# A four-layer graph network on one core: the order of the fourth layer's product stage and of the first row of maxima in the third

## The chip, the cores and the metric

The kernel runs on 1 core of one Trainium2 chip. The metric is the device time of one launch in microseconds (us), lower is better. The kernel before was timed in three runs: median 3102.18 us (3093.28 to 3103.3).

## The reference

The input x is 8 batches of 1024 nodes with 128 features; adj is one 1024 x 1024 0/1 matrix for all batches. Four layers follow each other, each as x = x + layer(relu(layernorm(x))). All are attention over the graph. The two that the change touches:

```python
# third layer: 8 heads of 16 features, softmax over the neighbours
q, k, v = jnp.split(jnp.einsum('fnc,ck->fnk', x, w_qkv), 3, axis=-1)
scores = jnp.einsum('fnhd,fmhd->fhnm', q, k) / jnp.sqrt(D)
attn = jax.nn.softmax(jnp.where(mask, scores, -1e9), axis=-1)
t = jnp.einsum('fhnm,fmhd->fnhd', attn, v).reshape(F, N, C)
# ... residual, layernorm, feed-forward, layernorm

# fourth layer: one head
h = jnp.matmul(x, W)
s1 = jnp.einsum('bnf,f->bn', h, a1)
s2 = jnp.einsum('bnf,f->bn', h, a2)
e = leaky_relu(s1[:, :, None] + s2[:, None, :], 0.2)
attention = softmax(where(adj[None] > 0, e, -9e15), axis=-1)
return elu(jnp.matmul(attention, h))
```

The first layer is attention with 4 heads and chunked softmax sums, the second graph attention with 8 heads.

## The kernel before

Everything stays in on-chip memory; one batch is worked at a time, in a hardware loop over the first seven batches (`batch(b, False)`) and once more for the last (`batch(b, True)`). Nodes are tiled as 8 tiles of 128. Each engine has its instructions written out in order by hand; engines wait for each other by semaphores (the `Signal` objects), and nothing is reordered by a planner. PSUM has 8 banks of 512 float32 columns, `ps[:, bank, :]`.

**Overlap of batches.** At the end of batch b the start of batch b+1 is prepared: VectorE takes the layernorm sums of the next input (`early_ln`, L776), GpSimd the inverse root (`early_root`, L433), VectorE the shift (`early_coef`, L788), ScalarE the normalised tiles (`early_norm`, L535). TensorE then turns them (`early_turn`, L1189, into banks 6 and 7), ScalarE copies them to hT (L541), TensorE makes the value rows in banks 4 and 5 (L1199) and two projections in banks 0 to 3 (L1210), and VectorE and ScalarE take them out (`early_values`, L793; `early_high_parts`, L546).

**Fourth layer.** hT holds the turned, normalised input, copied out by ScalarE at L568 in two halves. TensorE multiplies it tile by tile with w3cat, which is W with two columns more (for s1 and s2), into banks 0 to 2 (call at L1572, matmul in the helper's line L1254). VectorE copies out v3 and sd (L883 to L890), takes the maximum of s2 over its 8 values a partition (L923); TensorE turns that column, VectorE takes the maximum of the row, TensorE spreads it over the partitions (L1264 to L1269), and VectorE makes the bias and the arguments of the exponentials (L929 to L934). Meanwhile TensorE makes the s1 row for all partitions, a product with a broadcast column (L1343, matmul in L1244), ScalarE cuts and exponentiates it (L678, L681). A sum of v3 over all nodes (`csum`, L1577) is for nodes without neighbours; it enters the accumulators by a product with a single row of weights (L1587). Then VectorE makes one map for each of the 8 key tiles (L1141), and TensorE adds its product with the weighted values vf3 to 8 accumulators in banks 4 to 7 (L1593, 8 matmuls a key tile, two passes each in float32). VectorE inverts the denominators (L1145) and scales (L1148), and ScalarE and GpSimd finish with the elu and the residual. In a batch that is not the last, early_turn and early_projections stand on TensorE's queue ahead of the accumulators' first product.

**Third layer.** For each of 8 heads TensorE makes 16 natural score products (128 queries x 512 keys; `natural_scores(k)`, L1439, k counts over all heads, so k = 0 to 15 is head 0) and VectorE takes the masked maximum of each (`row_max(k)`, L1044), with banks 6 and 7 in turn: product k waits for the maximum of k-2. When a head's 16 maxima are there, TensorE turns them into a row (`max_row`, L1462, 8 transposes at L1469), VectorE writes it behind the stacked queries (`row_out`, L1055), and then the transposed scores of the head can start (`scores2`, L1472), with ScalarE's sigmoid behind them (L661) and the products with the values (L1489). In head 0 the natural products read `parts`; in the others they read stacks that DMAs write: head 1's is sent by ScalarE's queue after `parts_ready` (L647 to L650), the others by SyncE's. The order at the start, on TensorE, is: products 0 to 17, `max_row(0)`, products 18 and 19, `scores2(0)` in two halves, products 20 to 23, then a loop over 64 key tiles in which products 24 and up are placed ahead of the scores. VectorE has `row_out(0)` behind maximum 17. `keep_warm` (L1224) issues idle matmuls in the layernorm pauses.

Of the kernel before, what the change touches and what calls it, by code (L numbers as in the profile page):

```python
# [21 lines left out]
ALU = mybir.AluOpType  # L22
ACT = mybir.ActivationFunctionType
AX = mybir.AxisListType

P = 128
NT = 8
# [72 lines left out]
def program(nc, x, adj, w, out, B):  # L100
    with ExitStack() as ctx:
# [64 lines left out]
        dmx = sb("dmx", [P, 1])  # L166
# [90 lines left out]
        top1 = signal("top1", 1)  # L257
        top1T = signal("top1T", 1)
        top_diag = signal("top_diag", 2)
        top_ps = signal("top_ps", 2)  # L260
# [261 lines left out]
        def _(act):  # L522
# [18 lines left out]
            def early_turn_out(b, ahead):  # L541
                for half in range(2):
                    act.wait_ge(turned.sem, turned.next(b, ahead, half + 1))
                    actT.by(act.copy(hT[:, half * HALF:(half + 1) * HALF], ps[:, 6 + half, :]))

            def early_high_parts(b, ahead):  # L546
                for u in range(2):
                    act.wait_ge(qk_ps.sem, qk_ps.next(b, ahead, u + 1))
                    part_h.by(act.activation(qk0[:, u, :].rearrange("p (a n) -> p a n", a=2),
                                             ps[:, 2 * u:2 * u + 2, :], ACT.Identity, bias=bcol[:, u:u + 1]))  # L550

            def batch(b, last):
# [94 lines left out]
                act.wait_ge(parts_ready.sem, parts_ready.at(b, 2))  # L647
                for t, pair in enumerate(TERMS2):
                    for side in range(2):
                        copy_stack(act, 1, t, DH1, side, pair[side], DH1, 1)  # L650
# [51 lines left out]
        def _(ve):  # L702
# [90 lines left out]
            def early_values(b, ahead):  # L793
# [4 lines left out]
                    v0[:, :, :, :], ps[:, 4:6, :].rearrange("p a (t h f) -> p (a t) h f", h=H0, f=DH0), bv,  # L798
                    ALU.add))

            def batch(b, last):
# [81 lines left out]
                def gat_out_of_psum(nh, v, cat):  # L883

                    for g in range(3):
                        k = min(3, NT - 3 * g)
                        acc = ps[:, g, 0:k * cat].rearrange("p (t c) -> p t c", c=cat)
                        ve.tensor_copy(v[:, 3 * g:3 * g + k, :], acc[:, :, 0:D])
                        ins = ve.tensor_copy(sd[:, 3 * g:3 * g + k, 0:2 * nh], acc[:, :, D:D + 2 * nh])
                    lin_out.by(ins)  # L890

# [27 lines left out]
                def factors3():  # L919

                    ve.wait_ge(lin_out.sem, lin_out.at(b, 2))
                    d = sd[:, :, 1:2]
                    top1.by(ve.tensor_reduce(dmx[:, 0:1], d.rearrange("p t h -> p h t"), AX.X, ALU.max))  # L923
                    ve.wait_ge(top1T.sem, top1T.at(b, 1))
                    link(ve.tensor_reduce(dmc[0:1, :], ps[0:1, 6, 0:P], AX.X, ALU.max))
                    top_diag.by(ve.tensor_scalar(dmdiag[0:1, 0:1], ident[0:1, 0:1], dmc[0:1, 0:1], None,
                                                 ALU.mult))
                    ve.wait_ge(top_ps.sem, top_ps.at(b, 2))
                    link(ve.tensor_copy(dmax[:, 0:1], ps[:, 7, 0:1]))  # L929
                    link(ve.tensor_scalar(bias3[:, 0:1], dmax[:, 0:1], SLOPE - 1.0, GTOP, ALU.mult, ALU.add))  # L930
                    link(ve.tensor_scalar(arg[:, 0, :, 0:1], d, dmax[:, 0:1], SHIFT, ALU.subtract, ALU.add))
# [3 lines left out]
                                                   -SLOPE * SHIFT, None, ALU.add))  # L935

# [146 lines left out]
                for k in range(2 * NT + 2):  # L1083
                    row_max(k)
# [553 lines left out]
```

## Time and profile before

| | |
|---|---|
| median of three runs | 3102.18 us |
| the profiled execution's own time | 3102.21 us |
| its span, first to last instruction | 3100.4 us |
| mean granted clock of TensorE | 0.929 |
| busy share | PE 85%, PEld 35%, DVE 73%, ACT 51%, POOL 50% |
| matmuls of the third layer's natural products (L1448) | 353.2 us, 896 of them |
| VectorE's maxima (L1050) | 358.0 and 330.4 us, 512 each |
| values of the third layer (L1501) | 279.1 us |

PE is TensorE's matmuls, PEld its weight loads (they overlap), DVE VectorE, ACT ScalarE, POOL GpSimd, SP SyncE; ACTq and SPq are the DMA queues of two of them. The granted clock is a share of 2.4 GHz; in each stretch it is 1.0 or 0.5. A row's bracket tells how long the engine was idle before it and what ended that.

### The profile page before, as it was taken

How to read it: one execution, taken by the hardware profiler on the slowest of the kernel's cores; microseconds unless marked ns; L12 is line 12 of the kernel's file. 1: busy time of each engine (PE TensorE's matmuls, PEld its weight loads, DVE VectorE, ACT ScalarE, POOL GpSimd, SP SyncE). 2: the span in 40 equal slices, each digit the busy share in tenths (PEclk: the TensorE clock that was granted, in tenths of full speed). 3: DMA queues.
4: the chain of work that ended last, by engine and by line, in shares of the span. 5: the costliest groups of instructions: out<-in, count | busy, mean ns of one | idle time of the engine just before them, and what ended most of it. 6: DMA issues, size and time to landing. Idle time of an engine off the chain costs nothing.

```text
span 3100.4 us, 48803 instructions
## 1 busy us (share of the span) xinstructions
PE 2623.8 (85%) x15413; PEld 1092.0 (35%) x15413; DVE 2261.0 (73%) x6636; ACT 1568.6 (51%) x1685; POOL 1554.0 (50%) x786
## 2 busy tenths in 40 slices
PE   2888978889888898888988898887988879888897
PEld 1233352333533234332343323433334333433334
DVE  4786768777587866868758686686866868668775
ACT  0573625745357553565445554454644646357361
POOL 1464715656246562556525565254743547346471
PEclk9998999989899898989999899898999989999898
DMA  2021000210002100101002010020100210002100
GB/s 82 1 55 38 5 2 14 48 42 1 8 10 47 42 1 8 40 18 40 1 8 48 17 33 1 8 55 19 24 1 8 55 24 19 1 8 48 35 8 8
DMA packets 55358, 72.29 MB, mean 23 GB/s; under 512 B 15472, under 2 KB 34544, under 8 KB 55088
## 3 DMA queue, kind: packets, MB, share of 16 engines
q1 hardware_dynamic: 52016, 65.78, 9.2%
q10 hardware_dynamic: 3072, 3.15, 0.5%
q8 instruction: 140, 2.29, 0.3%
q14 instruction: 130, 1.06, 0.1%
HBM read 10.03 MB, written 4.19 MB: 5 GB/s over the span
## 4 chain that ended last, share of the span: by engine, by line
issue 37%; POOL 29%; PE 21%; DVE 6%; ACT 5%; POOLq 0%; ACTq 0%; DVEq 0%; DMA 0%
POOL maps L500 15%; PE ps L1593 4%; POOL parts L482 4%; PE ps L1296 3%; POOL maps L482 3%; PE ps L1306 3%; PE ps L1282 2%; ACT maps L587 2%; PE ps L1244 2%; POOL rstd L450 2%; POOL hn L482 2%; PE ps L1332 1%; PE ps L1220 1%; DVE maps L967 1%; PE ps L1210 1%
## 5 line engine op out<-in xcount | busy, mean ns | idle before, releaser
L500 POOL TENSOR_TENSOR maps<-maps,mask_t 128x1024 f32<-128x1024 f32 x304 | 643.3, 2134 | 235.6 <-ACT maps L661 234.9
L661 ACT ACTIVATE maps<-ps,bias 128x1024 f32<-128x1024 f32 x512 | 565.2, 1113 | 342.8 <-PE ps L1481 251.1
L1029 DVE SCALAR_TENSOR_TENSOR maps<-ps,ew,mask_t 128x1024 f32<-128x1024 f32 x336 | 405.8, 1273 | 34.3 <-PE ps L1349 34.3
L1050 DVE CUSTOM_DVE_ANT_0 junk<-ps,block_n,mhalf 128x512 bf16<-128x512 f32 x512 | 358.0, 747 | 59.2 <-issue 58.2
L1448 PE MATMUL ps<-arena 96*128 96x512 bf16 x896 | 353.2, 400 | 55.7 <-DMA arena<-parts 29.2
L1050 DVE CUSTOM_DVE_ANT_0 junk<-ps,block_n 128x512 bf16<-128x512 f32 x512 | 330.4, 687 | 59.1 <-issue 57.8
L967 DVE SCALAR_TENSOR_TENSOR maps<-ps,nlim_t 128x1024 f32<-128x1024 f32 x256 | 298.2, 1205 | 89.2 <-PE ps L1282 89.1
L1481 PE MATMUL ps<-arena 97*128 97x512 bf16 x1024 | 348.7, 386 | 0.0
L587 ACT ACTIVATE maps<-maps 128x1024 f32<-128x1024 f32 x256 | 268.3, 1056 | 150.4 <-DVE maps L967 146.3
L1229 PE MATMUL ps<-block_t,ident_b 128*128 128x512 bf16 x984 | 237.9, 393 | 87.1 <-DVE mv L838 87.1
L450 POOL TENSOR_TENSOR rstd<-mv,neg_half 128x4 f32<-128x4 f32 x96 | 95.6, 1010 | 419.0 <-DVE mv L838 419.0
L1501 PE MATMUL ps<-maps,v 128*32 128x512 f32 x2048 | 279.1, 603 | 0.0
L1374 PE MATMUL ps<-maps,arena 128*32 128x512 f32 x1600 | 219.3, 648 | 43.3 <-POOL maps L482 22.1
L1448 PEld LDWEIGHTS ps<-arena 96*128 96x128 bf16 x896 | 87.0, 97 | 412.1 <-DVE mneg L1050 173.5
L1282 PE MATMUL ps<-parts 32*128 32x512 f32 x1024 | 202.0, 680 | 24.6 <-DVE maps L967 12.4
L482 POOL TENSOR_TENSOR parts<-parts,mask_t 128x1024 f32<-128x1024 f32 x88 | 186.8, 2141 | 28.1 <-ACT parts L633 28.1
L1296 PE MATMUL ps<-maps,pick 128*32 128x512 f32 x1024 | 143.6, 634 | 53.2 <-ACT maps L587 53.2
L559 ACT ACTIVATE hn<-xr,shift,rstd 128x128 f32<-128x128 f32 x72 | 32.9, 489 | 295.1 <-DVE shift L848 292.8
L1229 PEld LDWEIGHTS ps<-block_t,ident_b 128*128 128x128 bf16 x984 | 94.1, 100 | 219.3 <-DVE mv L838 110.7
L509 POOL TENSOR_TENSOR xr<-xr,arena 128x1024 f32<-128x1024 f32 x8 | 18.8, 2351 | 297.2 <-ACT arena L689 297.2
L1484 PE MATMUL ps<-block_t,neg_ident_b 128*128 128x512 bf16 x416 | 162.6, 391 | 0.0
L482 POOL TENSOR_TENSOR maps<-maps,mask_t 128x1024 f32<-128x1024 f32 x64 | 135.7, 2141 | 10.0 <-ACT maps L633 10.0
(254 smaller groups left out, 4360.9 us busy)
## 6 DMA issues: line engine op xcount, KB each, us to landing
arena<-gsum SPq DMA_DIRECT2D x56, 512.0 KB, 5.4
arena<-parts SPq DMA_DIRECT2D x672, 32.0 KB, 2.0
maps<-in_adj SPq DMA_DIRECT2D x1, 4096.0 KB, 12.9
xin<-in_x SPq DMA_DIRECT2D x8, 512.0 KB, 3.9
out_x<-xr SPq DMA_DIRECT2D x8, 512.0 KB, 3.2
arena<-parts ACTq DMA_DIRECT2D x96, 32.0 KB, 2.0
wqkv<-in_L_gnn_w_qkv SPq DMA_DIRECT2D x1, 192.0 KB, 4.8
ffn<-in_L_gnn_w SPq DMA_DIRECT2D x2, 64.0 KB, 3.4
```

Source lines behind the costliest of these rows:

```text
L482: cut1_ready.by(gp.tensor_tensor(tile, tile, mask_t[:, 2 * (n % 4) + odd, :], ALU.mult))
L500: gated.by(gp.tensor_tensor(tile, tile, mask_t[:, n % NT, :], ALU.mult))
L587: p0_ready.by(act.activation(maps[:, n % 8, :], maps[:, n % 8, :], ACT.Exp, scale=-CLIP))
L661: p2_ready.by(act.activation(maps[:, n % 8, :].rearrange("p (a n) -> p a n", a=2), ps[:, 2 * (n % 2):2 * (n % 2) + 2, :], ACT.Sigmoid, bia ...
L967: clip_ready.by(ve.scalar_tensor_tensor(maps[:, n % 8, :].rearrange("p (a n) -> p a n", a=2), ps[:, 2 * pair:2 * pair + 2, :], 1.0, nlim_t ...
L1029: made1_ready.by(ve.scalar_tensor_tensor(made1[:, 2 * (k % RING1) + odd, :], ps[:, 2 * (h % 2):2 * (h % 2) + 2, :].rearrange("p a n -> p ( ...
L1050: nat_used.by(ve.tensor_tensor_reduce(junk[:, k % 3, :], ps[:, 6 + k % 2, :], block_n[:, it, half * HALF:(half + 1) * HALF], -1.0, half_mi ...
L1229: pe.matmul(ps[:, 0, :], ident_b[:, :], block_t[:, 0, 0:HALF], start=True, stop=True)
L1282: ins = pe.matmul(ps[:, h, :], qk0[rows, 1, c * P:(c + 1) * P], qk0[rows, 0, half * HALF:(half + 1) * HALF], start=True, stop=True)
L1448: ins = pe.matmul(ps[:, 6 + k % 2, :], stq[0:K2, h, rows], stk[0:K2, h, cols], start=True, stop=True)
L1481: ins = pe.matmul(ps[:, 2 * (n % 2) + half, :], stk[0:K2 + 1, h, jt * P:(jt + 1) * P], stq[0:K2 + 1, h, cols], start=True, stop=not blocked)
L1501: ins = pe.matmul(ps[c:c + 32, 4 + h % 2, :], v2[:, jt + odd, h, :], maps[:, (2 * m + odd) % 8, half * HALF:(half + 1) * HALF], start=(m % ...
```

## The change

Fourth layer:

- The maximum of s2 is no longer taken from sd and carried across: TensorE multiplies hT with the s2 column of w3cat, broadcast over 128 columns, into banks 2 and 3, so that every partition holds all 1024 values, and VectorE reduces them at once. The s1 row goes into banks 0 and 1 right behind, and then the rows with w3cat into banks 5 to 7.
- VectorE makes bias3, then copies sd and makes the arguments, and only then copies v3; early_coef comes behind all this. The weighted values now come ahead of the csum copy. ScalarE caps and exponentiates the s1 row first, then makes the weights, and then the early norms.
- The accumulators lie in banks 5, 6 and 7 (three, three and two tiles), csum in bank 4. early_turn stands behind key tile 1 (banks 2 and 3), the value rows behind tile 2 (banks 0 and 1), the projections behind tiles 4 and 6. early_values stands behind all eight maps.
- The inversion and the scaling are split 6 + 2 tiles.

Third layer: `max_row(0)` and `row_out(0)` stand behind product 15, and products 16 to 23 all behind `scores2(0)`. ScalarE issues those of head 1's stack copies that don't read the third part before it waits for `parts_ready`, the two others after it.

```diff
                 norm(2)
                 turn_out(hT, 10 + H1, 5)
-                if not last:
-                    early_norm(b, 1)
-                act.wait_ge(args_ready.sem, args_ready.at(b, 2))
-                weights.by(act.activation(ew[:, 0:2, :, 0:1], arg[:, 0:2, :, 0:1], ACT.Exp))
+                act.wait_ge(bias3_ready.sem, bias3_ready.at(b, 1))
                 act.wait_ge(rows_ps.sem, rows_ps.at(b, 3))
                 capped3.by(act.activation(gam3.rearrange("p (a n) -> p a n", a=2), ps[:, 0:2, :], ACT.Relu,
                                           bias=bias3[:, 0:1], scale=SLOPE - 1.0))
                 act.wait_ge(capped3.sem, capped3.at(b, 1))
                 gam3_ready.by(act.activation(gam3, gam3, ACT.Exp, bias=bias3[:, 1:2], scale=-1.0))
+                act.wait_ge(args_ready.sem, args_ready.at(b, 2))
+                weights.by(act.activation(ew[:, 0:2, :, 0:1], arg[:, 0:2, :, 0:1], ACT.Exp))
                 if not last:
+                    early_norm(b, 1)
                     early_turn_out(b, 1)
...
                 def factors3():
-                    ve.wait_ge(lin_out.sem, lin_out.at(b, 2))
-                    d = sd[:, :, 1:2]
-                    top1.by(ve.tensor_reduce(dmx[:, 0:1], d.rearrange("p t h -> p h t"), AX.X, ALU.max))
-                    ve.wait_ge(top1T.sem, top1T.at(b, 1))
-                    link(ve.tensor_reduce(dmc[0:1, :], ps[0:1, 6, 0:P], AX.X, ALU.max))
...
+                    ve.wait_ge(drow3_ps.sem, drow3_ps.at(b, 1))
+                    link(ve.tensor_reduce(dmax[:, 0:1], ps[:, 2:4, :], AX.XY, ALU.max))
+                    bias3_ready.by(ve.tensor_scalar(bias3[:, 0:1], dmax[:, 0:1], SLOPE - 1.0, GTOP, ALU.mult, ALU.add))
+                    ve.wait_ge(lin_ps.sem, lin_ps.at(b, IN3_PS + 1))
+                    for tiles, acc in banks3:
+                        ins = ve.tensor_copy(sd[:, tiles, 0:2], acc[:, :, D:D + 2])
+                    link(ins)
...
+                    for tiles, acc in banks3:
+                        ins = ve.tensor_copy(v3[:, tiles, 0, 0:D], acc[:, :, 0:D])
+                    lin_out.by(ins)
...
-                for k in range(2 * NT + 2):
+                for k in range(2 * NT):
                     row_max(k)
                 row_out(0)
-                for k in range(2 * NT + 2, 2 * NT + LEAD):
+                for k in range(2 * NT, 2 * NT + LEAD):
                     row_max(k)
...
                 if not last:
                     early_ln(b, 1)
+                factors3()
+                if not last:
                     early_coef(b, 1)
-                ve.wait_ge(lin_ps.sem, lin_ps.at(b, IN3_PS + 1))
-                gat_out_of_psum(1, v3[:, :, 0, 0:D], D + 2)
-                factors3()
...
                 for jt in range(NT):
-                    if jt == 2 and not last:
-                        early_values(b, 1)
                     step3_ready.by(ve.scalar_tensor_tensor(maps[:, jt, :], gam3, ew[:, 1, jt, 0:1], mask_t[:, jt, :],
+                if not last:
+                    early_values(b, 1)
...
                 max_row(0)
-                for k in range(2 * NT + 2, 2 * NT + 4):
-                    natural_scores(k)
...
                 scores2(0, 0)
                 scores2(0, 1)
-                for k in range(2 * NT + 4, 2 * NT + LEAD):
+                for k in range(2 * NT, 2 * NT + LEAD):
                     natural_scores(k)
...
-                lin_ps.by(rows_of(hT, w3cat[:, :], 0, D + 2, 3, turned_out(5)))
+                turned_out(5)(0)
+                turned_out(5)(1)
+                drow3_ps.by(project(2, w3cat[:, D + 1:D + 2].broadcast_to([P, P])))
+                rows_ps.by(project(0, w3cat[:, D:D + 1].broadcast_to([P, P])))
+                for t in range(NT):
+                    ins = pe.matmul(ps[:, 5 + t // 3, t % 3 * (D + 2):(t % 3 + 1) * (D + 2)],
+                                    hT[:, t * P:(t + 1) * P], w3cat[:, :], start=True, stop=True)
+                lin_ps.by(ins)
                 pe.wait_ge(lin_out.sem, lin_out.at(b, 2))
-                s_rows(H1, w3cat, D, 0)
-                top_across(1, 1)
...
                     for it in range(NT):
+                        ins = pe.matmul(rows3(it), maps[:, jt, it * P:(it + 1) * P], vf3[:, jt, :],
                                         start=False, stop=(jt == NT - 1), skip_group_check=True)
+                    if not last:
+                        if jt == 1:
+                            early_turn(b, 1)
+                        elif jt == 2:
+                            early_value_rows(b, 1)
+                        elif jt == 4:
+                            early_projection(b, 1, 0)
+                        elif jt == 6:
+                            early_projection(b, 1, 1)
```

## Rows read from the trace of the kernel before

**Rows 1.** The page, chain of waits: shares of the span by engine and line.

```profile
issue 37%; POOL 29%; PE 21%; DVE 6%; ACT 5%; POOLq 0%; ACTq 0%; DVEq 0%; DMA 0%
```

**Rows 2.** Stretches from L568 to L1145, batches 1, 3, 8, sum of all.

```profile
core 0: us, PE busy (x) PEld busy (x) DVE busy (x) ACT busy (x) POOL busy (x), PEclk, DMA share, GB/s
420.11:456.13 36.02, 30.16 (x210) 25.28 (x209) 16.74 (x39) 8.75 (x15) 1.64 (x1) 0.95 0.01 1
...
1176.90:1212.44 35.54, 30.52 (x213) 24.77 (x211) 16.50 (x38) 8.76 (x16) 1.64 (x1) 0.94 0.01 1
...
3060.57:3088.30 27.73, 24.36 (x181) 21.79 (x179) 14.18 (x24) 2.38 (x4) 0.00 (x0) 0.92 0.00 1
sum 286.44, PE 244.85 PEld 201.60 DVE 130.79 ACT 63.77 POOL 11.45; mean PE 30.61 PEld 25.20 DVE 16.35 ACT 7.97 POOL 1.43
```

**Rows 3.** Order of time, batch 3, fourth layer: start, length, engine, line, idle before.

```profile
1179.73 0.17 DVE L790 SCALAR_TENSOR_TENSOR early_shift<-early_mv,early_rstd 128x8 f32<-128x8 f32 x1 [1.75 <-POOL early_rstd L435]
1179.82 0.56 DVE L888 COPY v<-ps 128x384 f32<-128x384 f32 x1
...
1181.44 3.38 PE L1244 MATMUL ps<-hT,w3cat 128*128 128x512 f32 x4 [2.73 <-DVE sd L889]
...
1185.84 1.93 PE L1577 MATMUL ps<-v,ones 128*1 128x129 f32 x16
...
1187.71 1.10 PE L1192 MATMUL ps<-ident,hn 128*128 128x128 f32 x8
...
1188.29 1.15 ACT L681 ACTIVATE bufd<-bufd,bias 128x1024 f32<-128x1024 f32 x1
...
1190.45 2.05 PE L1199 MATMUL ps<-wT,hT 128*128 128x128 f32 x16 [1.64 <-ACT hT L544]
...
1192.34 3.60 PE L1210 MATMUL ps<-hT,wT 128*128 128x512 f32 x8
...
1193.68 7.25 DVE L1141 SCALAR_TENSOR_TENSOR maps<-bufd,ew,mask_t 128x1024 f32<-128x1024 f32 x6
...
1195.87 2.05 PE L1587 MATMUL ps<-csum,empty_row 1*128 1x129 f32 x16
...
1197.84 14.56 PE L1593 MATMUL ps<-gsum,maps 128*128 128x129 f32 x128
```

**Rows 4.** Stretch inside the four passes of L1244, batch 3.

```profile
1182.00:1183.00 1.00, 1.00 (x2) 0.33 (x1) 0.00 (x0) 1.00 (x3) 0.00 (x0) 0.50 0.00 0
```

**Rows 5.** Order of time, batch 3, start of the third layer's scores.

```profile
1024.76 0.75 DVE L1050 CUSTOM_DVE_ANT_0 junk<-ps,block_n,mhalf 128x512 bf16<-128x512 f32 x1
...
1027.68 1.03 PE L1448 MATMUL ps<-arena 96*128 96x512 bf16 x2 [2.97 <-DMA arena<-parts]
...
1028.64 1.01 PE L1469 MATMUL ps<-ident_b,mneg 128*1 128x128 bf16 x8
...
1029.69 0.70 DVE L1058 COPY arena<-ps 1x1024 bf16<-1x1024 bf16 x1
...
1030.53 0.59 PE L1481 MATMUL ps<-arena 97*128 97x512 bf16 x1
...
1035.03 0.61 PE L1448 MATMUL ps<-arena 96*128 96x512 bf16 x1 [0.18 <-DVE mhalf L1050]
```

**Rows 6.** Stretches from product 16 to L1103, batches 2 and 4.

```profile
648.41:769.02 120.61, 116.97 (x652) 39.05 (x653) 91.78 (x373) 70.85 (x65) 82.43 (x39) 0.94 0.08 18
...
1407.94:1526.05 118.11, 113.67 (x652) 38.21 (x653) 91.31 (x372) 70.87 (x65) 82.36 (x39) 0.98 0.08 18
```

**Rows 7.** Line L902, all 8: least, median and greatest ns, first and last start.

```profile
L902 DVE TENSOR_REDUCE dmc<-ps x8: 1224/1225/1226, 167.3 to 2812.1; 128x1 f32<-128x1024 f32 x8
```

**Rows 8.** Order of time, last batch, the copy of csum3.

```profile
3069.23 0.28 DVE L1133 COPY csum<-ps 1x129 f32<-1x129 f32 x1 [0.83 <-PE ps L1577]
```

**Rows 9.** Order of time, batch 4: product 15's maximum (VectorE), product 24 (TensorE).

```profile
1403.52 0.75 DVE L1050 CUSTOM_DVE_ANT_0 junk<-ps,block_n,mhalf 128x512 bf16<-128x512 f32 x1
...
1415.12 0.39 PE L1448 MATMUL ps<-arena 96*128 96x512 bf16 x1 [0.23 <-DVE mhalf L1050]
```

**Rows 10.** Stretch behind the first scores, batch 4.

```profile
1412.00:1416.00 4.00, 2.97 (x11) 0.88 (x10) 2.96 (x16) 1.14 (x2) 0.00 (x0) 0.88 0.24 53
```

More of the change, by code:

```diff
@@ L543, in early_turn_out @@
                     act.wait_ge(turned.sem, turned.next(b, ahead, half + 1))
-                    actT.by(act.copy(hT[:, half * HALF:(half + 1) * HALF], ps[:, 6 + half, :]))
+                    actT.by(act.copy(hT[:, half * HALF:(half + 1) * HALF], ps[:, 2 + half, :]))
             def early_high_parts(b, ahead):
@@ L646, in batch @@
                                     ps[:, 4:6, :].rearrange("p a (t h f) -> p (a t) h f", h=H1, f=DH1)))
[L647 to L650, printed above, removed]
+                for low in range(2):
+                    if low:
+                        act.wait_ge(parts_ready.sem, parts_ready.at(b, 2))
+                    else:
+                        act.wait_ge(part_h.sem, part_h.at(b, 4))
+                        act.wait_ge(mid_ready.sem, mid_ready.at(b, 2))
+                    for t, pair in enumerate(TERMS2):
+                        for side in range(2):
+                            if (pair[side] == 2) == bool(low):
+                                copy_stack(act, 1, t, DH1, side, pair[side], DH1, 1)
                 act.activation(act_tick[0:1, 0:1], neg_half[0:1, 0:1], ACT.Sigmoid)
@@ L1146, in batch @@
-                for g in range(2):
-                    after(inverse)
-                    elu_ready.by(ve.tensor_tensor(
-                        out3[:, g * HALF:(g + 1) * HALF].rearrange("p (a t f) -> p a t f", a=2, f=D),
-                        acc3[:, 2 * g:2 * g + 2, :, 0:D],
-                        rden[:, g * HT:(g + 1) * HT].rearrange("p (a t) -> p a t", a=2).unsqueeze(3).broadcast_to(
-                            [P, 2, 2, D]), ALU.mult))
+                pair3 = ps[:, 5:7, 0:3 * F3].rearrange("p a (t f) -> p a t f", f=F3)
@@ new lines, in batch @@
+                rest3 = ps[:, 7, 0:2 * F3].rearrange("p (t f) -> p t f", f=F3)
+                r6, r2 = rden[:, 0:6].rearrange("p (a t) -> p a t", a=2), rden[:, 6:8]
+                first = mark(ve.reciprocal(r6, pair3[:, :, :, D]))
+                second = mark(ve.reciprocal(r2, rest3[:, :, D]))
+                after(first)
+                elu_ready.by(ve.tensor_tensor(
+                    out3[:, 0:6 * D].rearrange("p (a t f) -> p a t f", a=2, f=D), pair3[:, :, :, 0:D],
+                    r6.unsqueeze(3).broadcast_to([P, 2, 3, D]), ALU.mult))
@@ L1153, in batch @@
+                after(second)
+                elu_ready.by(ve.tensor_tensor(
+                    out3[:, 6 * D:8 * D].rearrange("p (t f) -> p t f", f=D), rest3[:, :, 0:D],
+                    r2.unsqueeze(2).broadcast_to([P, 2, D]), ALU.mult))
                 assert chain[0] == dve.per, ("DVE_CHAIN", chain[0])
@@ L1522, in batch @@
                 v_ps.by(rows_of(hT, wqkv[:, 2 * D:3 * D], 4, D, 4))
-                for k in range(2, 2 * NT + 2):
+                for k in range(2, 2 * NT):
                     natural_scores(k)
```

90 lines of the change are left out of this document (34 added, 56 removed).

## The prediction

> **What bounds the kernel now.** The page's chain of waits comes first: it passes from engine to engine, with no line over 15% [rows 1]. So a share of busy time says nothing here, and each edit is worth what the end of its own stage moves. Two stages are touched in each of the 8 batches. I read the fourth layer by stretches, from the second half of hT (the end of L568) to the inversion L1145, then both stages in order of time.
>
> Fourth layer. The stretch takes 36.02 us in the first batch, 35.54 in the third, 27.73 in the last (which has no next batch to prepare), 286.44 over all eight, so 36.96 as the mean of the first seven [rows 2]. In order of time the reader is to see two parts [rows 3]. The first ends at 1190.45, 13.55 us after hT: VectorE stands in early_coef until GpSimd's root comes (1.75 idle), copies v3, and only then TensorE makes rows and carries the maximum across. From 1190.45 to 1212.4 TensorE never stops: next value rows 1.89, next projections 3.53, the one-row product of csum3 1.97, key tiles 14.56. VectorE's maps run ahead of it, so this part is TensorE's.
>
> The clock is the other thing to see. After VectorE's copies (TensorE idle for 2.73) the four passes of L1244 took 3.38 us, at a granted clock of 0.50, the 1.2 GHz level [rows 3, 4]. The mean clock of the stretches shown is 0.92 to 0.95 [rows 2]. A pass of 512 columns costs 0.43 at 2.4 GHz (3.53 for eight) and 0.85 at 1.2.
>
> Third layer. Product 15's maximum ends at 1025.51; products 16 and 17 then wait 2.97 for a DMA, the stack that ACT's queue sent; the transposes of the first row of maxima wait behind them, the row goes out at 1029.69, and the first scores start at 1030.53 [rows 5]. From product 16 to the end the stage takes 118.11 to 118.13 us in five batches, 120.54 and 120.61 in two, 117.58 in the last; the mean clock, 0.98 or 0.94, is all that differs (one batch of each form shown) [rows 6].
>
> **The change, part by part.** The sum goes against the profiled execution's own 3102.2 us (span 3100.4), the median of the runs to the first decimal.
>
> (a) Fourth layer, first part. A is the end of the second hT half. Removed: the wait for the root ahead of the copies, one tiny transpose, one tiny product and three small VectorE steps. Added: a product of 512 x 2 columns with the d column spread, and a maximum over 1024 PSUM columns, whose twin L902 takes 1.225 [rows 7]. After: d product A+0.06 to 1.8; maximum to 3.1; bias3 to 3.4. s rows to 3.5, v rows (16 passes, 1.89 as L1199 takes before L1210 starts) to 5.4. ACT caps by 4.7 and its exp (L681, 1.15) ends at 5.9. VectorE makes three copies of sd and three argument steps by 6.5 (0.18 each, as L790 with 0.17), and copies v3 to 7.9 (L888 0.56 for three tiles, so 1.4 for eight) [rows 3]. csum product 1.93, to 9.85; copy 0.28, to 10.15. ACT computes the early norms under this, from A+8.1; they are wanted at A+15.8, so anything up to 7.7 is hidden, and beyond that their excess is the cost.
>
> (b) Second part: one-row product 1.97, from A+10.2 to 12.2. Then the key tiles 14.56, with the turn (L1192, 1.0), value rows (1.9) and projections (3.5) between them: 21.0 more, A+33.2. First map: VectorE starts it behind csum_out, A+10.2, ends at 11.4, one each 1.22 later, while TensorE takes 1.82 a tile, so no wait. early_values now stands behind all eight maps and ends by A+22; the projection that needs its banks comes at A+27. ACT's copy of the turned halves lies under key tile 2 (1.82); past that it would be paid in full. Without loss of clock the stage thus ends at A+33.2. Without loss the old one ends at about 34.4 (its first batch took 36.02, of which 1.6 is a stretch of key tiles at 1.2 GHz). The gain is 1.1.
>
> The old mean is 36.96, so 2.6 a batch is clock and what follows from it. What does the new order lose? It still idles 2.5 us for VectorE's copies (A+5.4 to 7.9) and then runs the csum product and the one-row product, so I take the same 2.6. Bounds: nothing lost, 33.2; or csum doubled (1.9), the one-row product doubled (1.9) and a third stretch of 1.2 GHz over key tiles (1.7), 38.7. Taken: 35.9, a gain of 1.05 x 7 = 7.4; bounds +26 to -12.
>
> (c) The last batch has no root wait, so it loses: its old csum_out was ready 8.94 after hT (3060.57 to 3069.51), now 10.2 [rows 2, 8], and one stretch of slow clock more is likelier. Taken: 1.7 slower; bounds 0 to 3.5. Two reciprocals for one and the split elu: 0.1 a batch; the set-up's extra wait for v_ready, under 1.0. Taken together: 0.5.
>
> (d) Third layer. Counted from product 15's maximum: transposes 0.05 to 1.1, row_out to 1.8, first scores 1.9 to 3.6 (four bf16 passes of 512 at half clock, 0.43 each), product 16's maximum starts at 4.3 and each takes some 0.7 (0.75 with its start overlapped) [rows 5]. Product 24, which opens the steady loop, then starts at about 9.0. ACT's stack is ahead of that: ten of its twelve issues no longer wait for parts_ready, and even where they land now (2.97 after product 15) they are earlier than the first scores end. Before, product 24 came 9.5 after product 15's maximum in batch 3, but 10.85 in batch 4 [rows 5, 9]. Batch 3's pattern holds in two batches (+0.5 each), batch 4's in five (+1.85 each); in the last batch the stack landed early and I reckon 1.2 lost. Sum: 9.0 gained.
>
> (e) What speaks against it. Products 18 and 19, 1.03 us of TensorE's work, used to fill row_out. In batch 4 the clock rose right behind the first scores, to a mean of 0.88 over 1412 to 1416 [rows 10]. Moved behind the scores, the products leave TensorE idle during row_out, and then run at VectorE's 0.69 each: 0.43 of work in each 0.69. So I expect the 1.2 GHz level to last into the steady loop in all batches, not in two. The price of that is read from the two stretches: 120.61 - 118.11 = 2.5 [rows 6]. I take 2.0 in each batch, 16, against the 5 that two batches pay now: 11 lost. (d) and (e) together: 2 lost. Bounds: nothing of (e), 9 + 5 = 14 gained; twice (e), 18 lost.
>
> Sum: -7.4 + 1.7 + 0.5 + 2.0 = -3.2, so 3099.
>
> A rule stands against (b)'s loss. The row: after 2.73 us of waiting for VectorE's copies the clock was 0.50 [rows 4]. The Trainium skill, "TensorE: Matmul & The Clock Gate", section "Loop structure matters more than you think", says that a VectorE copy out of PSUM between bursts of matmuls doesn't break the warmth. By it (b) would lose nothing and rival 1 would be the forecast; this trace disagrees at that place.
>
> **Rivals.** Rival 1, the gap costs no clock. The new gap is 2.5, the old one 2.73, and in the first batch the mean clock of the stretch was 0.95 in spite of it [rows 2]. Every batch then ends near A+33.2: 3.7 x 7 = 26 gained instead of 7.4, last batch even: 3102 - 26 + 0.5 + 2 = 3079; with a part of it, 3084. Against it: the csum and one-row products follow the gap.
>
> Rival 2, slower: the third layer's thin products. The place is products 16 to 23, run one by one behind the first scores. If TensorE is too idle there for the clock to rise until well into the steady loop, and this in every batch, it costs 2.5 and up to twice that. It decides from about 3.6 us a batch, where (d), (a) and (b) are used up and 9.3 more lost: 3102 - 7.4 + 2.2 - 9 + 5 x 8 - 5 = 3123. For it: two batches already show the long form. Against it: the steady loop is dense and ends the slow stretch by itself.
>
> Rival 3, the third layer's edit does nothing: the scores start earlier and wait for the same product 24. Then (d) and (e) are 0, 3097, inside the forecast.
>
> **How the numbers follow.** A change under 0.3% (9.3 us) can't be told from none here. Forecast with rival 3: 0.47, own range 3092 to 3110. Rival 1: 0.28. Rival 2: 0.20. Something else, either side: 0.05. Faster 0.31, same 0.47, slower 0.22. The range 3077 to 3122 takes both rivals nearly whole and leaves out some 2 in 10.
>
> **What would show it.** L1593's end from hT: 35.9 as a mean right; 33 to 34 is rival 1; over 37 refutes (b). The d product should start within 0.1 of hT and cap by A+4.7. csum at half clock after its gap in about half of the batches. In the third layer the first sigmoid should come 3 to 4 us earlier, product 24 only 0.5 to 2, and the clock over the ten us behind it be 0.5 for some 3 to 5 us in each batch; if the stretch from product 16 on takes as long as before, (e) is wrong. Wrong altogether: a stage I hold untouched (first or second layer) moving by more than 1 us a batch.

## The result: slower by 1.2%, and where the profile puts it

The changed kernel takes 3138.11 us (median of 4 runs, 3136.76 to 3139.64) against 3102.74 for the kernel before on the same chip (4 runs, 3093.28 to 3106.09). The ratio is 1.0121, with a 95% interval of 1.0101 to 1.0141. Forecast was 3099, in a range of 3077 to 3122: the result lies outside it, 16 us above the upper end.

The profiled execution took 3136.76 us, its span 3135.0 us (before 3100.4), and the mean granted clock fell from 0.929 to 0.912. The chain of waits of the page is nearly the one before [rows 1], and still says nothing of the place:

```profile
issue 38%; POOL 29%; PE 23%; DVE 5%; ACT 5%; POOLq 0%; ACTq 0%; DVEq 0%
```

So I cut both traces at the same instructions in each batch and summed the parts over eight batches (us):

| part | before | after | difference |
|---|---|---|---|
| set-up, to the first batch | 83.4 | 82.6 | -0.8 |
| first and second layer | 1357.3 | 1360.0 | +2.7 |
| third layer, from the sum of h to L1103 | 1113.3 | 1119.3 | +6.0 |
| normalisation, L1103 to the end of hT | 226.0 | 229.6 | +3.7 |
| fourth layer, hT to the reciprocal | 286.5 | 309.7 | +23.2 |

Together +34.8, the difference of the spans (34.6) to 0.2; what is left out, mainly the end of each batch behind the reciprocal, is 33.9 before and 33.8 after. Two thirds of it stand in the fourth layer. These are its stretches in the changed kernel, in the form of [rows 2]; the columns are the stretch and its length, each engine's busy time, the granted clock (PEclk) and the DMA share and rate:

```profile
420.19:459.69 39.50, 36.69 (x216) 29.89 (x216) 16.89 (x35) 8.98 (x16) 1.64 (x1) 0.82 0.00 1
802.57:842.03 39.46, 36.66 (x216) 29.86 (x216) 16.90 (x35) 8.98 (x15) 1.64 (x1) 0.82 0.00 1
1184.90:1224.34 39.44, 36.63 (x216) 29.85 (x216) 16.90 (x35) 8.98 (x16) 1.64 (x1) 0.82 0.01 1
...
3089.45:3122.87 33.42, 30.52 (x184) 25.68 (x184) 14.60 (x22) 2.50 (x4) 0.00 (x0) 0.79 0.00 1
sum 309.67, PE 287.18 PEld 234.82 DVE 132.85 ACT 65.38 POOL 11.46; mean PE 35.90 PEld 29.35 DVE 16.61 ACT 8.17 POOL 1.43
```

Two things are to be seen. The granted clock is 0.82 where it was 0.94 and 0.95, and 0.79 in the last batch. And the first seven stretches are alike to 0.06 us: they begin 382.3 to 382.4 us apart, so these batches have one length. Before, the same stage took 35.54 to 38.88 in the first seven batches, and from one end of the stage to the next it was 376.2 to 379.5.

Batch 3 in order of time shows which work ran at half clock (columns as in [rows 3]; rows between these are left out):

```profile
1184.96 5.65 PE L1246 MATMUL ps<-hT,w3cat 128*128 128x512 f32 x8 [0.69 <-ACT hT L567]
1188.77 1.23 DVE L921 TENSOR_REDUCE dmax<-ps 128x1 f32<-128x1024 f32 x1 [2.79 <-PE ps L1246]
1190.64 1.11 ACT L680 ACTIVATE bufd<-ps,bias 128x1024 f32<-128x1024 f32 x1 [5.74 <-PE ps L1246]
1193.33 1.35 DVE L933 COPY v<-ps 128x384 f32<-128x384 f32 x3
1194.73 2.67 PE L1570 MATMUL ps<-v,ones 128*1 128x129 f32 x16 [2.34 <-DVE v L933]
1197.44 0.28 DVE L1135 COPY csum<-ps 1x129 f32<-1x129 f32 x1 [1.43 <-PE ps L1570]
1197.78 3.80 PE L1579 MATMUL ps<-csum,empty_row 1*128 1x129 f32 x16 [0.37 <-DVE csum L1135]
1201.51 4.75 PE L1585 MATMUL ps<-gsum,maps 128*128 128x129 f32 x21
```

And the stretches beside these rows:

```profile
1184.96:1188.40 3.44, 3.44 (x4) 1.50 (x5) 0.94 (x11) 0.00 (x0) 1.64 (x1) 0.50 0.02 5
1190.50:1192.30 1.80, 1.80 (x17) 1.70 (x15) 0.00 (x0) 1.62 (x2) 0.00 (x0) 1.00 0.00 0
1195.70:1197.40 1.70, 1.70 (x9) 0.73 (x6) 0.32 (x1) 1.70 (x5) 0.00 (x0) 0.51 0.00 0
1197.70:1201.50 3.80, 3.72 (x16) 3.51 (x16) 3.80 (x5) 0.27 (x1) 0.00 (x0) 0.50 0.00 0
1201.50:1205.90 4.40, 4.40 (x21) 4.39 (x21) 4.40 (x4) 0.00 (x0) 0.00 (x0) 0.50 0.00 0
1206.00:1224.00 18.00, 18.00 (x140) 16.09 (x140) 2.51 (x3) 3.30 (x4) 0.00 (x0) 1.00 0.01 2
```

At 1.2 GHz run the whole d product (the first four of the eight passes of L1246, 0.86 each against 0.43, so 1.7 lost; the other four are the s1 row), much of the csum product (2.67 against 1.93, 0.7 lost), the whole one-row product (3.80 against 1.97, 1.8 lost) and 4.4 us of key tiles (2.2 lost). That is 6.4 a batch. Between the s1 row and the pause the clock is full, and so it is for the rest.

The third layer after the change, around its first scores in batch 3 (in order of time, then stretches):

```profile
1032.83 0.75 DVE L1049 CUSTOM_DVE_ANT_0 junk<-ps,block_n,mhalf 128x512 bf16<-128x512 f32 x1
...
1033.64 1.01 PE L1459 MATMUL ps<-ident_b,mneg 128*1 128x128 bf16 x8 [0.86 <-DVE mneg L1049]
...
1034.69 0.70 DVE L1057 COPY arena<-ps 1x1024 bf16<-1x1024 bf16 x1 [1.10 <-PE ps L1459]
...
1035.54 0.59 PE L1471 MATMUL ps<-arena 97*128 97x512 bf16 x1 [0.88 <-DVE arena L1057]
...
1042.93 0.61 PE L1438 MATMUL ps<-arena 96*128 96x512 bf16 x1 [0.18 <-DVE mhalf L1049]
```

```profile
1035.50:1043.60 8.10, 6.82 (x13) 1.65 (x15) 5.33 (x26) 1.11 (x1) 1.32 (x1) 0.50 0.24 52
1043.60:1049.00 5.40, 5.40 (x14) 1.81 (x13) 3.70 (x15) 2.53 (x3) 2.12 (x1) 0.50 0.24 53
1049.00:1053.00 4.00, 3.50 (x17) 1.18 (x16) 3.87 (x17) 3.18 (x4) 3.11 (x2) 1.00 0.22 49
1043.59:1156.19 112.60, 108.89 (x622) 36.73 (x630) 85.76 (x348) 69.65 (x63) 80.48 (x38) 0.98 0.07 16
```

Product 15's maximum ends at 1033.58, the scores start 2.0 later, and product 24 starts at 1042.93. The clock stays at 0.50 for 5.4 us into the steady loop. From product 24's maximum to L1103 every batch takes 112.6. Before, six batches took 110.43 to 110.46 and two 112.54 and 112.61, the two with the low clock that [rows 6] shows.

### The profile page after: what moved, and what is told of

Same layout as the page of the kernel before. It is cut to its first block, busy times and chain, and to the rows that moved or that the text cites. A ratio compares the mean times of both kernels' runs of the same rounds, so it can differ in the third digit from the quotient of the medians.

```text
span 3135.0 us, 48702 instructions
## 1 busy us (share of the span) xinstructions
PE 2683.0 (86%) x15309; PEld 1128.6 (36%) x15421; DVE 2266.9 (72%) x6620; ACT 1571.0 (50%) x1685; POOL 1555.0 (50%) x786
## 4 chain that ended last, share of the span: by engine, by line
issue 38%; POOL 29%; PE 23%; DVE 5%; ACT 5%; POOLq 0%; ACTq 0%; DVEq 0%
POOL maps L499 15%; PE ps L1585 4%; POOL parts L481 4%; PE ps L1290 3%; POOL maps L481 3%; PE ps L1300 3%; PE ps L1246 2%; PE ps L1276 2%; ACT maps L586 2%; POOL rstd L449 2%; PE ps L1222 2%; POOL hn L481 2%; DVE maps L966 1%; PE ps L1579 1%; PE ps L1326 1%
## 5 line engine op out<-in xcount | busy, mean ns | idle before, releaser
L1438 PE MATMUL ps<-arena 96*128 96x512 bf16 x896 | 367.2, 413 | 29.4 <-DVE mhalf L1049 19.0
L1471 PE MATMUL ps<-arena 97*128 97x512 bf16 x1024 | 357.8, 396 | 9.7 <-DVE arena L1057 7.0
L1491 PE MATMUL ps<-maps,v 128*32 128x512 f32 x2048 | 279.1, 603 | 0.0
L1300 PE MATMUL ps<-maps,v 128*32 128x512 f32 x1024 | 140.6, 621 | 0.0
```

What stands on the lines that cost most here:

```text
L1438: ins = pe.matmul(ps[:, 6 + k % 2, :], stq[0:K2, h, rows], stk[0:K2, h, cols], start=True, stop=True)
L1471: ins = pe.matmul(ps[:, 2 * (n % 2) + half, :], stk[0:K2 + 1, h, jt * P:(jt + 1) * P], stq[0:K2 + 1, h, cols], start=True, stop=not blocked)
L1491: ins = pe.matmul(ps[c:c + 32, 4 + h % 2, :], v2[:, jt + odd, h, :], maps[:, (2 * m + odd) % 8, half * HALF:(half + 1) * HALF], start=(m % ...
```

## The experiments

Each ratio is against the kernel before, measured beside it. "Fourth stage" is the stretch of [rows 2].

**One part at a time.** The first kernel has the fourth layer of the change and the third layer of before; the second the reverse. VectorE's order and the stack copies of ScalarE go with the lines shown.

```diff
 # e1_fourth_only: in the changed kernel, the third layer's order put back
-                for k in range(2, 2 * NT):
+                for k in range(2, 2 * NT + 2):
                     natural_scores(k)
                 max_row(0)
+                for k in range(2 * NT + 2, 2 * NT + 4):
+                    natural_scores(k)
...
 # e2_third_only: in the kernel before, the same lines the other way
```

> The third layer is as before, the fourth as changed. The changed kernel lost 35 us: by stages 23.2 in the fourth layer (309.65 against 286.46 over 8 batches), 6.0 in the third (1119.3 against 1113.3), the rest in layers the change doesn't touch. Theory 1 (the fourth layer's new order is the loser, by TensorE's clock at its start): about 3125, between 3118 and 3132, the fourth stage 38 to 39.5 us a batch. Rival (the third layer is the loser, and the fourth looks bad only since it meets the clock in a bad phase that the third sets): 3095 to 3108, the fourth stage under 37.

> The fourth layer is as before, the third as changed. Theory 1: the first scores start 4 us earlier, product 24 about 1 us earlier, and some 5 us of 1.2 GHz behind it give 2 back: 3102 to 3112. Rival (the third layer is the loser): 3125 or more.

The fourth layer alone: 3117.59 us (10 runs, 3104.91 to 3127.7) against 3102.87, ratio 1.0044 (1.0020 to 1.0068). Its stage sums to 286.8, as before: the first seven mean 36.20 (0.76 less than before), and the last takes 33.36 where it took 27.73. Its other parts are longer (first and second layer +6.9, third +3.7, normalisation +1.1). The third layer alone: 3113.44 (10 runs, 3111.91 to 3114.72), ratio 1.0023 (1.0008 to 1.0037); its own layer +8.6, the normalisation +3.1. So each part by itself is a loss, 14.7 and 10.6; together they cost 35, some 10 more than their sum. For the fourth layer alone neither expectation holds as written: the time is just under the first (3118 to 3132), but the stage is short, as the second had it (under 37). The new order by itself doesn't put the low clock at the worst place in every batch; together with the third layer's edit it did. The third layer alone came 1.4 above its 3102 to 3112, with the fourth stage (the old order there) at 36.91, as before. Three stretches of the first kernel's fourth stage:

```profile
1175.07:1212.56 37.49, 34.69 (x216) 29.00 (x216) 17.14 (x37) 8.98 (x16) 1.64 (x1) 0.86 0.01 1
1555.21:1588.06 32.85, 30.05 (x216) 25.04 (x216) 17.14 (x37) 8.98 (x15) 1.64 (x1) 1.00 0.01 1
3067.41:3100.77 33.36, 30.47 (x184) 25.67 (x184) 14.59 (x21) 2.49 (x3) 0.00 (x0) 0.79 0.00 1
```

The second row is the one to look at. The same instructions, in a batch with the clock at 1.00 throughout, take 32.85. So the new order is as short as I had worked out (33.2) when it has its clock, and the 39.46 of the full change is 6.6 us of clock and nothing else.

**What keeps the clock low in the fourth stage.** Theories: the pause in which TensorE waits for VectorE's copies of v3; or the one-row product, which keeps one of 128 rows at work. The first kernel fills the pause with nine products of 512 columns whose result nobody reads; the second makes the one-row product 128 rows tall, with zeros in the rest (both tiles are set to zero in the set-up), same passes and columns.

```diff
 # e3_filled_pause
                 lin_ps.by(ins)
+                keep_warm(9, bank=4)
                 pe.wait_ge(lin_out.sem, lin_out.at(b, 2))
```

```diff
 # e4_tall_row
-        csum3 = sb("csum3", [1, D + 1])
+        csum3 = sb("csum3", [P, D + 1])
-        empty_row = sb("empty_row", [1, N])
+        empty_row = sb("empty_row", [P, N])
-                    pe.matmul(rows3(it), empty_row[0:1, it * P:(it + 1) * P], csum3[0:1, 0:F3],
+                    pe.matmul(rows3(it), empty_row[:, it * P:(it + 1) * P], csum3[:, 0:F3],
```

> The changed kernel with 9 idle bf16 products of 512 columns on TensorE between the w3cat rows and the wait for v3 (2.3 us of pause now, about 1.95 us of filling at 2.4 GHz), into the bank that csum uses next. Theory 1 (the clock falls behind that pause): the csum product back to 1.9 us from 2.7, one of the slow stretches gone, the fourth stage 36 to 37.5 instead of 39.5: 3138 - 7 x 2.5 = about 3120. If the one-row product alone brings the clock down, only 0.7 a batch: 3133. Rival (the new order costs by itself, whatever the clock): 3138 or, with the filling in the way, up to 3150.

> The changed kernel with the one-row product made 128 rows tall: the row of nodes without neighbours and csum3 get 127 rows of zeros under them, so the same 16 passes of the same 129 columns run with 128 active rows. Theory 1 with its second half (passes with one active row leave the clock low as an idle engine does): the clock rises before the key tiles, 1.5 us of the product and 2.2 us of key tiles come back: 3138 - 8 x 3.4 = about 3111. Rival (a pass is a pass, the rows don't matter): no change, 3138.

Both theories hold, with the stage at 36.0 in both runs (36 to 37.5 expected for the first, 3.4 less than 39.5 for the second). Filled pause: 3110.11 us (10 runs, 3103.98 to 3116.42), ratio 1.0004 (0.9982 to 1.0026), fourth stage 35.99 as the mean of seven, last 30.4. Tall row: 3118.77 (7 runs, 3108.19 to 3120.49), ratio 1.0038 (1.0014 to 1.0061), stage 36.03 as the mean of seven, alike to 0.1, last 30.06; the time is 8 above the 3111 expected, since the first two layers took 7.7 more than in the changed kernel. First the filled pause, batch 3, in order of time (the csum and the one-row product at full speed, the low clock come back later, in the key tiles), then stretches of the csum product, the one-row product and the key tiles behind them:

```profile
1190.59 1.93 PE L1571 MATMUL ps<-v,ones 128*1 128x129 f32 x16 [0.40 <-DVE v L933]
1192.89 2.05 PE L1580 MATMUL ps<-csum,empty_row 1*128 1x129 f32 x16 [0.37 <-DVE csum L1135]
1194.87 5.48 PE L1586 MATMUL ps<-gsum,maps 128*128 128x129 f32 x32
```

```profile
1190.60:1192.50 1.90, 1.90 (x16) 1.24 (x16) 1.24 (x2) 1.86 (x5) 0.00 (x0) 1.00 0.00 0
1192.90:1194.80 1.90, 1.90 (x16) 1.84 (x16) 1.90 (x2) 0.92 (x3) 0.00 (x0) 1.00 0.00 0
1194.90:1197.00 2.10, 2.10 (x12) 2.10 (x12) 2.10 (x3) 0.00 (x0) 0.00 (x0) 0.58 0.00 0
```

Key tiles without any pause before them ran at 0.58: what went ahead was the one-row product. The tall row, batch 3, stretches of that product (first and second part), then the whole of the second low stretch of the stage and what follows it:

```profile
1195.10:1196.50 1.40, 1.39 (x6) 1.40 (x7) 1.40 (x2) 0.22 (x1) 0.00 (x0) 0.50 0.00 0
1196.50:1197.60 1.10, 1.10 (x12) 1.10 (x11) 1.10 (x2) 0.00 (x0) 0.00 (x0) 0.98 0.00 0
1193.15:1196.50 3.35, 2.98 (x14) 2.04 (x13) 1.94 (x4) 2.17 (x6) 0.00 (x0) 0.50 0.00 0
1196.60:1218.20 21.60, 21.60 (x171) 19.51 (x170) 9.24 (x8) 3.30 (x4) 0.00 (x0) 1.00 0.01 2
```

Here the clock rises within the product, where with one row it rose 4.4 us behind its end. Sixteen passes with one active row did for the clock as little as a pause. Since a change of any kind also moves the batch against the clock, one has to ask whether that alone did it. It did not: in batch 3 of the changed kernel and of the tall row alike the clock is low from hT to 4.0 and 4.1 us behind it and falls again at 10.8 and 10.9; with the thin product it comes back at 21.1, with the tall one at 14.3.

**Both mends with either third layer.** The next two kernels carry the filled pause and the tall row; e5_fourth_filled_tall has the third layer of before, e13_after_fill_tall the changed one.

> The fourth layer as changed, with the 9 filling products and the 128-row form of the one-row product; the third layer as before. If both losses of the fourth stage are the clock's, its stage comes to 33 to 34.5 a batch against 36.2 in the run with the fourth layer alone and 36.96 before: 3117.6 - 16 = about 3100, at best 3085. If the clock falls elsewhere instead (the stage's other pauses): 3110 or more.

> The changed kernel with the two mends of the fourth layer alone, the third as changed. Fourth stage 34.2 a batch instead of 39.5: 3138 - 41 = 3097; against 3086 for the same fourth with the old third that leaves about 10 for the third layer's part of the change. If the third's thin start matters only by the rhythm it sets: 3086 to 3090.

With the old third layer: 3086.32 us (6 runs, 3084.04 to 3093.78), ratio 0.9958 (0.9945 to 0.9971), fourth stage 34.23 and 28.72, where about 3100 was expected. With the new one: 3094.78 (10 runs, 3090.68 to 3096.82; 3097 expected), ratio 0.9967 (0.9947 to 0.9987), stage 34.7 to 34.8 and 32.66 in turn, last 26.63. The mended order of the fourth layer gains. Whether the third layer's edit, unmended, takes some of it away can't be told: the two intervals overlap. The last kernel differs from the filled pause by the tall row alone, and there its batch 3 (hT at 1178.45) has no low clock behind the first 4.4 us, where the filled pause had the clock low again from 14.7 to 18.1, over key tiles:

```profile
1182.90:1213.20 30.30, 29.53 (x221) 24.70 (x219) 15.31 (x23) 8.98 (x15) 0.00 (x0) 1.00 0.00 1
```

**The third layer's thin products.** Here one idle product stands behind each of products 17 to 23 and two behind the transposes of the first row of maxima; e9_third_filled has the changed fourth layer, e12_third_filled the old one.

```diff
                 max_row(0)
+                keep_warm(2, bank=2)
                 for k in range(2 * NT, 2 * NT + LEAD):
                     natural_scores(k)
+                    if k >= 2 * NT + 1:
+                        keep_warm(1, bank=2)
```

> The changed kernel with idle bf16 products on TensorE in the third layer's start: two behind the first row of maxima, one behind each of products 17 to 23, in the place that products 18 and 19 had. Theory (the thin stretch there keeps the clock at 1.2 GHz for 5.4 us into the steady loop): the clock rises before product 24, the stretch from maximum 24 to the end 110.4 instead of 112.6, the third layer 2 us shorter a batch: 3138 - 16 = 3122, give or take what the new rhythm does to the fourth. Rival (the steady loop's start is slow for another reason, the queue or the DMAs): 3138 or more, since filling only stands in the way.

> The fourth layer as before, the third as changed with its idle products. Third layer 137.1 a batch against 139.2 before and 140.2 with the bare change: 3113 - 24 = 3089, faster than the kernel before by 14. If the filled form gains only in the rhythm of the changed kernel: 3100 or more.

In e9_third_filled the third layer falls from 1119.3 to 1096.9 (before 1113.3), its steady part to 110.45 in all batches, at a clock of 1.00, while the fourth stage keeps its low clock (batch 3 of each):

```profile
1036.51:1146.97 110.46, 106.53 (x622) 35.94 (x630) 85.45 (x350) 69.65 (x63) 80.44 (x38) 1.00 0.08 17
1175.26:1214.43 39.17, 36.38 (x216) 29.71 (x216) 17.13 (x36) 8.98 (x15) 1.64 (x1) 0.83 0.01 1
```

3113.85 us (7 runs, 3106.96 to 3115.87), ratio 1.0028 (1.0005 to 1.0052), against 3122 expected. The edit fills two gaps at once, that around `row_out(0)` and those between the paced products, so it doesn't tell which of them kept the clock low. With the old fourth layer the third layer gains as much (1098.0), but that layer's stage grows to 37.4 to 37.7 and the whole is 3096.63 (10 runs, 3087.88 to 3111.73), ratio 0.9978 (0.9953 to 1.0004): no difference that can be told, where 3089 was expected (the profiled execution, 3088.02, is one of the shortest). What one stage gained, another gave back in part.

**All three mends.**

> The changed kernel with all three mends: idle products in the third layer's start, 9 idle products in the fourth layer's pause, the one-row product 128 rows tall. If the losses are TensorE's clock in these three places, the stages add up: third layer 137.1 a batch (139.9), fourth stage 34.2 (39.5), last batch 28.7 (33.4): 3138 - 22 - 41 = 3075, and under 3085 in any case. If the batch finds another rhythm that puts the slow stretches elsewhere: 3090 to 3110.

3069.36 us (6 runs, 3061.57 to 3074.67; 3075 expected), ratio 0.9881 (0.9848 to 0.9913): 1.2% faster than the kernel before and 2.2% faster than the changed one, by idle products and zeros alone. Batches 3 and 4 of its fourth stage, and batch 3 of its steady part:

```profile
1167.57:1202.28 34.71, 33.85 (x225) 26.56 (x225) 16.89 (x35) 8.98 (x15) 1.64 (x1) 0.94 0.01 1
1543.18:1575.84 32.66, 31.80 (x225) 25.77 (x225) 17.14 (x37) 8.99 (x15) 1.64 (x1) 1.00 0.00 1
1029.20:1139.65 110.45, 107.02 (x631) 35.94 (x630) 85.45 (x350) 69.68 (x63) 80.45 (x38) 1.00 0.08 17
```

**Are the equal batches a cause?** If the changed kernel has fallen into a rhythm in which the low clock always meets the same work, a delay put into each batch should not simply be added. Linked writes of a scratch tile on VectorE, ahead of the normalisation, lengthen each batch: four of them by 1.72 us, ten by 4.35 (the normalisation's part takes 30.42 and 33.05 instead of 28.70). The four were put into the kernel before as well.

```diff
+                for _ in range(4):
+                    link(ve.memset(pause[:, :], 0.0))
                 ln(xr, 6, 2, lambda g: after(final[g]))
```

> The changed kernel with about 1 us of nothing on VectorE (four waited-for memsets of 128x256) ahead of the fourth layer's layernorm, on the path of every batch. In the changed kernel all batches take 382.3 us and meet TensorE's slow stretches at the same places; in the kernel before they take 376.9 to 379.2 with differing places. Theory 2 (the batch has locked to a rhythm in which the slow stretches always lie worst: over the csum product, the one-row product and two key tiles): a shift of the rhythm frees it, so that the time falls although work was added, to 3115 to 3130. Rival (the new order loses the same in any rhythm): 3138 + 8 = 3146.

> The kernel before with the pause that took 1.7 us a batch in the changed one (and cost nothing there: 3137.3 against 3138.1). The absorbing rhythm is a thing of the changed kernel: here the batches have no common length, and the pause shows in full, 3103 + 8 x 1.7 = 3117. Rival (any kernel of this kind absorbs it): 3103 to 3106.

> The same with ten memsets, about 2.5 us a batch. Theory 2: the rhythm is another again, and the time is not that of the short pause plus 12: anything from 3120 to 3160, with other lengths of the fourth stage than 39.5. Rival: 3138 + 20 = 3158, the fourth stage 39.5 in every batch.

Before with the delay: 3123.23 us (10 runs, 3108.52 to 3138.03), against 3101.35, ratio 1.0060 (1.0032 to 1.0089): 10 to 28 slower for 13.8 us of added work, so it shows in full, as expected, and more than that can't be told. The changed kernel with the same delay: 3137.31 (4 runs, 3133.94 to 3138.16), ratio 1.0121 (1.0104 to 1.0138), the time without it. I had written 3115 to 3130, or 3146, and neither came. With the long delay, 34.8 us of added work: 3138.71 (4 runs, 3129.4 to 3145.18), ratio 1.0115 (1.0092 to 1.0138), inside the wide 3120 to 3160 that I had written and not 3158. The fourth stage gives most of the work back, 287.8 in sum with the short delay and 276.2 with the long one, against 309.7. (The profiled execution of the long delay is the slowest of its four, 8.3 longer than that of the changed kernel.) With the short delay (batches 3 and 8):

```profile
1183.76:1221.24 37.48, 34.68 (x216) 29.23 (x216) 16.86 (x34) 8.98 (x16) 1.64 (x1) 0.86 0.01 1
3091.59:3120.05 28.46, 25.57 (x184) 22.50 (x184) 14.60 (x22) 2.49 (x3) 0.00 (x0) 0.94 0.00 1
```

With the long one (batches 3, 4 and 6), where one program has the stage at three clocks:

```profile
1191.02:1230.28 39.26, 36.45 (x216) 29.60 (x216) 16.64 (x33) 8.98 (x16) 1.64 (x1) 0.82 0.01 1
1577.33:1611.82 34.49, 31.69 (x216) 26.68 (x216) 16.62 (x33) 8.98 (x15) 1.64 (x1) 0.95 0.01 1
2341.49:2374.34 32.85, 30.05 (x216) 25.04 (x216) 16.63 (x32) 8.98 (x15) 1.64 (x1) 1.00 0.01 1
```

**Where the next projections stand.** In e14_early_ahead the turn, value rows and projections of the next batch go back in front of the one-row product, so that dense work lies between the csum product and it.

```diff
+                if not last:
+                    early_turn(b, 1)
+                    early_value_rows(b, 1)
+                    early_projection(b, 1, 0)
+                    early_projection(b, 1, 1)
                 pe.wait_ge(csum_out.sem, csum_out.at(b, 2))
```

> The changed kernel with the next batch's turn, value rows and projections back ahead of the one-row product instead of between the key tiles (early_values again behind the second map). TensorE's work is the same; what was the gap and the thin product now has 6.4 us of dense work between csum and the one-row product. If the interleaving exposes the thin product behind a pause, this frees it: fourth stage 36 to 37 a batch instead of 39.5, 3138 - 20 = 3118. If the interleaving gains by itself (TensorE never waits for the early norms): the early turn waits 1.5 us for them, and the stage is 39 to 41.

3116.27 us (7 runs, 3110.31 to 3119.44), ratio 1.0044 (1.0029 to 1.0059). The stage takes 37.05 in each of the first seven batches (36 to 37 expected) at a clock of 0.90, and these batches 378.9. So 2.4 of the 39.46 go with the move of the projections between the key tiles, while the third layer is 5.3 longer over the eight batches (1124.5). The gain of 22 over the changed kernel is in the fourth stage, by its clock.

## Why the prediction was wrong

By its own steps, against the profiled executions (forecast -3.2, measured +34.6):

- **(a)** The front came late: the maximum started at A+3.9 instead of 1.9, the cap ended at A+6.8 (4.7), the copies of v3 at A+8.4 (6.5). That is the first failed assumption: I let the d product run at 2.4 GHz, since only the pause inside the stage was on my list, but TensorE comes into the stage from the normalisation, where it has pauses too (in batch 3 it was busy for 4.22 of the last 6.82 us), and the clock was at 0.50 when the product began.
- **(b)** This step failed, and its mis-sized term is the clock. The length without it was right (33.2; a batch with full clock took 32.85). Its loss was taken as 2.6 a batch, "the same" as before, and measured 6.6. The stage came to 39.46, where over 37 was to refute the step, and above my bound of 38.7, which left out the d product's 1.7. The bound had named the other three terms (csum, one-row product, key tiles: 1.9, 1.9 and 1.7; measured 0.7, 1.8 and 2.2), and I put them at the far end of the range, as what a bad batch might meet. Every batch met them: +17.5 instead of -7.4.
- **(c)** The last batch was taken 1.7 slower, bound 3.5; it was 5.7 slower (33.42), by the same clock. Small things: 0.5 taken, set-up -0.8.
- **(d)** Product 24 started 9.35 after product 15's maximum, 9.0 forecast. To its maximum the third layer gained 7.0 over eight batches, 9.0 forecast.
- **(e)** Right in kind and size: the low clock lasted 5.4 us into the steady loop in all batches ("3 to 5") and cost 2.15 in each (2.0 taken). Against the two batches that paid before, 12.9 lost, 11 forecast. The first sigmoid came 4.1 earlier in the mean, counted from the sum of h, and bought nothing, as written. Filling the gaps brought the 2.15 back in all eight.
- **Not on the list:** the normalisation, +3.7 (28.7 in every batch, where before it took 27.7 to 28.7), and the first two layers, +2.7.

The misses are 28.9 in the fourth layer, 4.0 in the third, 3.7 and 2.7 in these two and -1.3 in the set-up: 38.0, the distance from -3.2 to +34.6 to 0.2.

Rival 2 had the sign, and gave 3123 for 3138, but its place was wrong: the third layer cost 6.0, not the 26 it needed. Rival 3 falls too: the third layer's edit moved both its terms, and by itself cost 10.6. Rival 1 falls as a rule for every batch. After 2.34 us of waiting for the copies the clock was 0.51, and it was 1.00 at the same product once the wait was filled; yet in the batch of 32.85 the same wait cost no clock. The Trainium skill, "TensorE: Matmul & The Clock Gate", section "Loop structure matters more than you think", says that a copy out of PSUM between bursts of matmuls doesn't break the warmth, and has the next matmuls follow immediately. Here they wait 2.3 to 2.7 us for the copy. So these two runs refute only the rule as the prediction used it, without that condition; with the wait filled, the trace agrees with what the Trainium skill says.

Behind all of it was an assumption I didn't state: that the mean over batches of before is a property of an order of work, to be corrected by parts. The kernel before takes 35.54 to 38.88 for the same instructions, at clocks of 0.82 to 0.95; the mean is that of a mixture, and a change shifts the mixture. The changed kernel has one member of it only, the longest. That its two parts cost 35 together and 25 apart, and that 1.7 us more work a batch costs nothing there, both fit this; no run shows it by itself.

How the batches come to be equal is shown in part. In each of the fifteen traces all changes of the granted clock (over 100 a run) lie, to 0.003 us, on one evenly spaced series of instants that runs through the whole execution, whatever the kernel does. The Trainium skill, "TensorE: Matmul & The Clock Gate", section "What's actually happening", says of the hardware's look at activity that it is free-running and doesn't start with the kernel; the traces agree with that. Six kernels settled, at 375.5, 378.9 or 382.3 us a batch, good and bad ones among them, and each of these lengths is, to 0.1 us, a whole number of the steps of that series. In such a kernel the changes of the clock meet the same work in every batch. What stays open is why a kernel settles at all, and what decides in which length. That the batch slides until it fits is argued, not shown.

## What to carry to other kernels

When work is reordered around a short wait of TensorE, count the clock of everything behind the wait as part of its price, and count products with one active row as waiting; products paced one by one by another engine, with the gap ahead of them, were a second such place here. Look at each batch rather than at the mean: if the same instructions take 35.5 to 38.9 us at clocks of 0.82 to 0.95, the bounds must allow every batch to be the worst one. Then fill the wait with idle products and give thin products zeros for rows; here that turned a change that lost 1.2% into one that gains 1.2%.

## What the hardware showed that was not expected

- Sixteen passes with one active row keep or bring down the clock: key tiles that followed them without a pause ran at 0.58, and the same passes with 128 rows let it rise from 0.50 to 0.98 within the product. The stage went from 39.46 to 36.03 by that alone, with the clock falling at the same place in both kernels.
- Added work can vanish: 1.72 us a batch cost nothing (3137.31 against 3138.11), and 4.35 us a batch nothing that can be told (3138.71, runs from 3129 to 3145), because low clock went away elsewhere. In the kernel before, the 1.72 us a batch cost 10 to 28 us in all. A removed or added microsecond is no test of what lies on the path while the clock moves with it.
- Idle products between products that VectorE paces cost no time: with them the start of the third layer got shorter, 27.31 to 26.67 us from the sum of h to product 24's maximum, and the steady part behind it 112.6 to 110.45.
